# An attention group in a fused vision-text layer: two weight squares of ScalarE placed behind the softmax, and their sums in the next group

## The chip, the cores and the metric

The kernel runs on one core of a Trainium2 chip. The metric is the device time of one execution, in microseconds (us). Engines: TensorE (PE in the profile; PEld are its weight loads), VectorE (DVE), ScalarE (ACT), GpSimd (POOL) and SyncE (SP, which issues most DMAs). Each engine runs its own queue of instructions in order; they wait for each other by semaphores.

## What is computed

One layer on 32 images with 77 text tokens each, all in float32. Cut to what matters:

```
h = concat(cls, patches(x) @ W_emb + b_emb) + pos, txt      # 32 x 114 tokens, 192 wide
n = layernorm(h)
q, k, v = split(n @ W_qkv + b_qkv)
h = h + softmax(q k^T / sqrt(192)) v
n = layernorm(h)
gate scores = sqrt(softplus(n @ gate_w)); top 2 of 8 experts, by scores + gate_bias
h = h + shared_expert(n) + sum of the 2 chosen experts(n)
expert(n) = (silu(min(n @ W1, 10)) * clip(n @ W3, -10, 10)) @ W2   # 192 -> 768 -> 192
```

## The kernel before

The program has three stages. First the patches are embedded. Then comes attention, in 8 groups of 4 images (NG = 8, G = 4). The last stage, two thirds of the time, is the expert network, which the change doesn't touch.

**Weights.** Float32 matrices are used as a high and a low part in float16. There are 9 weight sets (the shared expert and 8 experts) of three matrices, called units: m = 0 (W1), 1 (W3) and 2 (W2). A unit is prepared in these steps:

- SyncE loads it into one of three float32 buffers (`stage`, buffer m for unit m), once the low part of the same unit of the set before has been made (`load_unit`, L343 to L347).
- ScalarE squares it and sums each row (`unit_sq`, L661): the *square*. It waits for the load.
- TensorE adds the sums of all rows by a product with ones (`norm`, L890) into bank 2 or 3: the *sum*.
- VectorE makes a power-of-two scale from the sum (`scales`, L1168 to L1173): the *scale step*. It releases `w_scale`.
- ScalarE writes the scaled *high part* (`unit_hi`, L652), which releases `w_hi`.
- The *low part* is the scaled matrix less the high part: on GpSimd for unit 0 (`unit_lo`, three passes, L504 to L507), on VectorE for units 1 (L1182, L1187) and 2 (L1182).

Two sets are prepared ahead of attention, the other seven in groups 0 to 6, one in each (`set_at`, `unit_at`).

**A group.** The work of group g stands in loops over g in each engine's queue, written out by hand (ScalarE from L736, TensorE from L971, VectorE from L1288, GpSimd from L533, SyncE from L403). The chain through them:

1. TensorE forms a query product of 2 x 5 matrix products (L981 to L985), ScalarE copies it out (L743).
2. TensorE forms V in two halves of 10 small products (L1003 to L1007), in banks 2 and 3. VectorE evacuates both (L1308). The first sum of the set stands behind V.
3. TensorE transposes the next group's normalised activations (L955), then the probabilities of the group before, then forms the scores (L1022, L1023), which releases `s_full`.
4. ScalarE copies the transposed activations out twice (L728, L729, for both halves of the width), also after `s_full`. It copies the transposed probabilities (L762) and computes the exponentials (L766, 4 of them), after VectorE's row maxima (L1318).
5. TensorE forms the context products of the group before (L1038). VectorE adds them to h (L1332), takes statistics (L1194, L1198), normalises the next activations (L1203, L1212) and, after GpSimd's reciprocal roots (L513, L515), the results of the second layernorm (L1203, L1299), which ScalarE copies out again transposed (L774, L776).

Banks 2 and 3 are used in turn by V, the sums and the context products. The list `VC` says in which order, and `vc_bank` makes TensorE wait until VectorE has read the use before the last.

In ScalarE's queue the squares and high parts stand between these steps, and in VectorE's queue the low part of unit 1 stands ahead of the V evacuation:

```
for k in set_at(g - 1):
    unit_lo(3 * k + 1)
if g < NG:
    for a in range(2):
        n = VCNO["v", g, a]
        dve.wait_ge(vc_full, n + 1)
```

Of the kernel before, what the change touches and what calls it, by code (L numbers as in the profile page):

```python
# [16 lines left out]
def early_fusion_layer(nc: bass.Bass, x, txt, w_emb, b_emb, pos, cls, w_qkv, b_qkv, gate_w, gate_bias,  # L17
# [57 lines left out]
    with ctx:  # L75
# [210 lines left out]
        def unit_at(g, m):  # L286
            return [3 * k + m for k in set_at(g)] if g >= 0 else []
# [25 lines left out]
        VC = []  # L313
        for g in range(NG + 1):
            if g < NG:
                VC += [("v", g, 0), ("v", g, 1)]
                VC += [("b", u) for m in range(2) for u in unit_at(g, m)]
            if g >= 1:
                VC += [("c", g - 1, 0), ("c", g - 1, 1)]
            VC += [("b", u) for u in unit_at(g, 2)]  # L320
        VCNO = {u: n for n, u in enumerate(VC)}

        RANK_BANK = 6 + RANK_STEP % 2
# [321 lines left out]
        def _(act):  # L645
# [10 lines left out]
            def unit_sq(u):  # L656

                e, m = UNITS[u]
                act.wait_ge(stage_in[u % NST], stage_full(u))
                n, at, q = UCOLS[m], w_at(e, m), 4 * (u // 3 % 2) + m  # L660
                act.activation(W16[:, at:at + n].bitcast(BF16), stage[:, u % NST, 0:n], ACT.Square,  # L661
                               accum_out=squares[:, q:q + 1]).then_inc(w_sq, 1)
# [73 lines left out]
            for g in range(NG + 3):  # L736
                if g < NG:
                    if g >= 1:
                        act.wait_ge(s_full, g)
                    for m, n in enumerate((DM, DT + 1)):  # L740
                        act.wait_ge(qk_full, 2 * g + m + 1)
                        act.wait_ge(a_inv, 2)
                        act.activation(tq[0:n, m, :], banks[0:n, m, 0:G * T], ACT.Identity, scale=ascale[0:n, 1:2],  # L743
                                       bias=tbias[0:n, m:m + 1]).then_inc(qk_free, 1)
                if g >= 3:
                    bank = use_ready(act, "gate", g - 3)
                    act.activation(logits[0:T, (g - 3) * G * NE:(g - 2) * G * NE], banks[0:T, bank, 0:G * NE],
                                   ACT.Copy, scale=1.0 / XSC).then_inc(tr_free, 1)
                for u in unit_at(g, 0):
                    unit_sq(u)  # L750
                for u in unit_at(g - 1, 2):
                    unit_hi(u)
                if g + 1 < NG:
                    xn_evac(g + 1)
                for u in unit_at(g, 1):
                    unit_sq(u)
                    unit_hi(u - 1)
                if 1 <= g <= NG:
                    bank = use_ready(act, "p", g - 1)
                    if g >= 2:  # L760
                        act.wait_ge(vc_full, VCNO["c", g - 2, 1] + 1)
                    act.activation(probT[0:T, :], banks[0:T, bank, 0:G * T], ACT.Copy).then_inc(tr_free, 1)  # L762
                if g < NG:
                    act.wait_ge(max_ready, g + 1)
                    for s in range(G):
                        act.activation(prob[0:T, s * T:(s + 1) * T], banks[0:T, 4, s * T:(s + 1) * T], ACT.Exp,  # L766
                                       bias=negmax[0:T, s:s + 1],
                                       accum_out=rowsum[0:T, G * (g % 2) + s:G * (g % 2) + s + 1]).then_inc(exp_done, 1)
                for u in unit_at(g, 2):
                    unit_sq(u)  # L770
                    unit_hi(u - 1)
                if 2 <= g < NG + 2:
                    bank = use_ready(act, "sm", g - 2)
                    act.activation(xsT[:, 0, :], banks[:, bank, 0:G * T], ACT.Copy).then_inc(tr_free, 1)  # L774
                    bank = use_ready(act, "st", g - 2)
                    act.activation(xsT[0:DT, 1, :], banks[0:DT, bank, 0:G * T], ACT.Copy).then_inc(tr_free, 1)  # L776

            act.wait_ge(e_abs, 1)
            act.activation(rt[1][0:T, :], rt[0][0:T, :], ACT.Exp).then_inc(e_exp, 1)
# [55 lines left out]
        def _(pe):  # L835
# [135 lines left out]
            for g in range(NG + 3):  # L971
                if g < NG:
# [4 lines left out]
                    for m, (n, at) in enumerate(((DM, 0), (DT + 1, DM))):  # L977
# [5 lines left out]
                        pe.matmul(dst, m_lo[:, at:at + n], xh[:, 0, :], start=False, stop=False)  # L983
                        pe.matmul(dst, m_tl[:, at:at + n], xh[:, 1, :], start=False, stop=False)
                        pe.matmul(dst, m_tl[:, at:at + n], xl[:, 1, :], start=False, stop=True).then_inc(qk_full, 1)  # L985
                for u in unit_at(g - 1, 2):
                    norm(u, 1)
                if g >= 3:
                    pe.wait_ge(tr_free, TRNO["st", g - 3] + 1)
# [36 lines left out]
                if 2 <= g < NG + 2:  # L1026
                    pe.wait_ge(xs_ready, g - 1)
                    transposes("sm", g - 2, lambda s: xs[0:T, g % 2, s, 0:DM], DM)
                    transposes("st", g - 2, lambda s: xs[0:T, g % 2, s, DM:D], DT)
                for u in unit_at(g, 1):  # L1030
                    norm(u, 1)
                if 1 <= g <= NG:
                    pe.wait_ge(tr_free, TRNO["p", g - 1] + 1)
                    for a in range(2):
                        bank = vc_bank("c", g - 1, a)
                        for s in range(2):
                            b = 2 * a + s
# [111 lines left out]
        def _(dve):  # L1149
# [138 lines left out]
            for g in range(NG + 2):  # L1288
# [4 lines left out]
                if 2 <= g:  # L1293
# [3 lines left out]
                        dve.wait_ge(tr_full, TRNO["st", g - 4] + 1)  # L1297
                    link(normalise(g - 2, lambda s: xs[0:T, g % 2, s, 0:D], mv2, rstd2))
                    dve.tensor_copy(xs[0:T, g % 2, :, D:DX], xs[0:T, g % 2, :, DM:D]).then_inc(xs_ready, 1)  # L1299
                for u in unit_at(g - 1, 2):  # L1300
                    scales(u, 1)
                for k in set_at(g - 1):
                    unit_lo(3 * k + 1)
# [12 lines left out]
                if g < NG:  # L1316
                    dve.wait_ge(s_full, g + 1)
                    dve.tensor_reduce(negmax[0:T, :], banks[0:T, 4, 0:G * T].rearrange("p (s k) -> p s k", s=G),  # L1318
                                      axis=AX.X, op=ALU.max, negate=True).then_inc(max_ready, 1)
                for u in unit_at(g, 1):  # L1320
                    scales(u, 1)
                if 1 <= g <= NG:
                    dve.wait_ge(exp_done, G * g)
                    r = G * ((g - 1) % 2)
# [314 lines left out]
```

## Time and profile before

| | us |
|---|---|
| median of 3 runs | 913.14 |
| lowest and highest | 910.18, 913.92 |
| the profiled execution | 911.49 |
| its span, first to last instruction | 909.4 |
| busy: TensorE, VectorE, ScalarE, GpSimd | 734.4, 548.3, 415.8, 428.9 |

The profile's page covers the whole span in forty slices; attention lies between about 100 and 296 us. The chain of waits on the page ends in the last stage and tells 4% of the span. The attention stage is read from the timelines of each engine, where a row gives start, duration, engine, line, operation, tiles, how many instructions are merged in it, and in brackets how long the engine stood idle before it and what released it.

### The profile page before, as it was taken

What the parts mean: (1) busy time and instruction counts of PE and PEld (TensorE: products, weight loads), DVE (VectorE), ACT (ScalarE), POOL (GpSimd) and SP (SyncE); (2) the same over time, 40 slices, a digit from 0 to 9 for tenths busy, and PEclk for the clock granted to TensorE, in tenths of its full rate; (3) what the DMA queues carried; (4) which work ended last, traced back from release to release, by engine and by line L of the source; (5) the groups of instructions that cost most, each with busy time, mean ns of one, the idle gap of its engine ahead of it and who ended that gap; (6) DMA issues with size and microseconds to landing.
All of it is one profiled execution on the core that took longest, in us unless ns stands there. A gap on an engine that the chain in (4) does not pass through costs nothing. (4 is left out here: it accounts for less than half of the span.)

```text
span 909.4 us, 18747 instructions
## 1 busy us (share of the span) xinstructions
PE 734.4 (81%) x6126; PEld 630.1 (69%) x6127; DVE 548.3 (60%) x1059; ACT 415.8 (46%) x717; POOL 428.9 (47%) x424
## 2 busy tenths in 40 slices
PE   3789555867787687998726999999999999999992
PEld 2455434656676466887625998888888888888892
DVE  2154555565554799985523776766666667666671
ACT  2531355666662233444313555554555455554551
POOL 2200434444331144888873555555555555555541
PEclk9958566577786699999967999999999999999997
DMA  9730232444442111222212222222222222222325
GB/s 211 197 95 1 70 96 72 121 133 131 131 130 81 42 29 25 43 38 37 18 16 50 43 43 40 45 40 40 44 43 44 46 40 45 40 40 41 61 29 145
DMA packets 50644, 60.01 MB, mean 66 GB/s; under 512 B 7699, under 2 KB 42959, under 8 KB 50543
## 3 DMA queue, kind: packets, MB, share of 16 engines
q1 hardware_dynamic: 30527, 39.59, 15.4%
q0 software_dynamic: 20080, 19.92, 14.4%
q8 instruction: 23, 0.38, 0.2%
q14 instruction: 14, 0.11, 0.0%
HBM read 42.38 MB, written 19.84 MB: 68 GB/s over the span
## 5 line engine op out<-in xcount | busy, mean ns | idle before, releaser
L576 POOL DMA_INDIRECT acc<-arena x72 | 126.8, 1761 | 133.6 <-DMA acc<-arena 99.3
L1539 DVE SCALAR_TENSOR_TENSOR arena<-arena,bscale 128x512 f16<-128x512 f32 x141 | 106.1, 753 | 136.1 <-ACT arena L813 135.8
L1073 PE MATMUL banks<-arena,W 128*128 128x256 f16 x612 | 169.1, 276 | 21.4 <-DVE arena L1511 10.6
L813 ACT ACTIVATE arena<-arena,bscale 128x512 f16<-128x512 f32 x153 | 110.3, 721 | 158.7 <-DVE arena L1527 158.6
L1074 PE MATMUL banks<-arena,W 128*128 128x256 f16 x612 | 168.7, 276 | 0.0
L1075 PE MATMUL banks<-arena,W 128*128 128x256 f16 x612 | 168.7, 276 | 0.0
L1076 PE MATMUL banks<-arena,W 128*128 128x256 f16 x612 | 168.6, 276 | 0.0
L1077 PE MATMUL banks<-arena,W 128*128 128x256 f16 x612 | 168.5, 275 | 0.0
L1093 PE MATMUL banks<-W,arena 128*128 (+1 forms) x612 | 151.6, 248 | 13.0 <-ACT arena L793 9.3
L1095 PE MATMUL banks<-W,arena 128*128 (+1 forms) x612 | 151.6, 248 | 0.0
L1094 PE MATMUL banks<-W,arena 128*128 (+1 forms) x612 | 151.6, 248 | 0.0
L804 ACT ACTIVATE arena<-banks,bscale 128x512 f32<-128x512 f32 x153 | 104.6, 683 | 96.7 <-PE banks L1077 96.7
L1523 DVE TENSOR_SCALAR arena<-banks,bscale 128x512 f32<-128x512 f32 x153 | 123.3, 806 | 11.2 <-PE banks L1077 10.8
L1527 DVE SCALAR_TENSOR_TENSOR arena<-arena 128x512 f32<-128x512 f32 x153 | 107.8, 705 | 17.6 <-ACT arena L804 0.7
L590 POOL DMA_INDIRECT arena<-xrows,arena x72 | 73.7, 1024 | 40.6 <-POOL arena L584 29.6
L608 POOL DMA_INDIRECT slot_table<-pairs,arena x64 | 78.7, 1230 | 19.5 <-issue 19.2
L1073 PEld LDWEIGHTS banks<-arena,W 128*128 (+1 forms) x612 | 60.5, 99 | 32.5 <-DVE arena L1511 9.7
L1093 PEld LDWEIGHTS banks<-W,arena 128*128 128x128 f16 x612 | 60.0, 98 | 18.2 <-ACT arena L793 6.7
L1076 PEld LDWEIGHTS banks<-arena,W 128*128 (+1 forms) x612 | 60.4, 99 | 7.8
L1075 PEld LDWEIGHTS banks<-arena,W 128*128 (+1 forms) x612 | 60.5, 99 | 7.7
L1077 PEld LDWEIGHTS banks<-arena,W 128*128 (+1 forms) x612 | 60.4, 99 | 7.5
L1074 PEld LDWEIGHTS banks<-arena,W 128*128 (+1 forms) x612 | 60.5, 99 | 5.8
(230 smaller groups left out, 1259.7 us busy)
## 6 DMA issues: line engine op xcount, KB each, us to landing
arena<-in_L_ffn_w SPq DMA_DIRECT2D x16, 384.0 KB, 3.2
arena<-in_L_ffn_w SPq DMA_DIRECT2D x32, 192.0 KB, 4.0
arena<-in_L_ffn_w SPq DMA_DIRECT2D x8, 576.0 KB, 5.4
arena<-xrows SPq DMA_DIRECT2D x14, 256.0 KB, 2.7
W<-in_x SPq DMA_DIRECT2D x6, 576.0 KB, 11.6
acc<-arena POOLq DMA_DIRECT2D x15, 192.0 KB, 4.1
out<-acc SPq DMA_DIRECT2D x1, 2496.0 KB, 10.3
xrows<-arena SPq DMA_DIRECT2D x8, 308.0 KB
```

What stands on the lines that cost most here:

```text
L576: pool.indirect_dma_start(out=acc, out_offset=IO(sidx[:, SUB * q + u:SUB * q + u + 1], 0), in_=ysb[:, q, u, :], in_offset=None, compute_op ...
L813: act.activation(hhi[:, r, :], act_h[:, n_of(c, r) % 2, :], ACT.Copy, scale=bscale[:, 3, ds(c + 2 * i, 1)]).then_inc(hhi_ready, 1)
L1073: pe.matmul(dst, hi, xT[:, q, 0, :], start=True, stop=False)
L1074: pe.matmul(dst, hi, xT[:, q, 1, :], start=False, stop=False)
L1075: pe.matmul(dst, lo, xT[:, q, 0, :], start=False, stop=False)
L1076: pe.matmul(dst, tails, xT[:, q, 2, :], start=False, stop=False)
L1077: mm = pe.matmul(dst, tails, xT[:, q, 3, :], start=False, stop=True)
L1093: pe.matmul(dst, hhi[:, r, cols], hi, start=first, stop=False)
L1094: pe.matmul(dst, hlo[:, r, cols], hi, start=False, stop=False)
L1095: mm = pe.matmul(dst, hhi[:, r, cols], lo, start=False, stop=last)
L1523: dve.tensor_scalar(act_h[:, q, :], banks[:, 2 + q, 0:HW_], bscale[:, 1, p], bscale[:, 2, p], ALU.min, ALU.max).then_inc(clamp_ready, 1)
L1527: dve.scalar_tensor_tensor(act_h[:, q, :], act_s[:, q, :], SILU_LIMIT, act_h[:, q, :], ALU.min, ALU.mult).then_inc(hid_ready, 1)
```

## The change

On ScalarE the second square and the first high part move from ahead of the copy of the probabilities to behind the exponentials. The second high part moves from behind the third square to the next group, where it stands behind the next set's first square, together with the third. The third square moves behind the copies of the second layernorm. On TensorE and VectorE the sum and the scale step of the second unit move to the next group, ahead of those of the third. `VC` follows. Nothing is added or left out.

```
@@ the list VC
-                VC += [("b", u) for m in range(2) for u in unit_at(g, m)]
+                VC += [("b", u) for u in unit_at(g, 0)]
             if g >= 1:
                 VC += [("c", g - 1, 0), ("c", g - 1, 1)]
-            VC += [("b", u) for u in unit_at(g, 2)]
+            VC += [("b", u) for m in (1, 2) for u in unit_at(g, m)]
@@ ScalarE
                 for u in unit_at(g, 0):
                     unit_sq(u)
-                for u in unit_at(g - 1, 2):
+                for u in unit_at(g - 1, 1) + unit_at(g - 1, 2):
                     unit_hi(u)
                 if g + 1 < NG:
                     xn_evac(g + 1)
-                for u in unit_at(g, 1):
-                    unit_sq(u)
-                    unit_hi(u - 1)
...
-                for u in unit_at(g, 2):
+                for u in unit_at(g, 1):
                     unit_sq(u)
                     unit_hi(u - 1)
...
+                for u in unit_at(g, 2):
+                    unit_sq(u)
@@ TensorE
-                for u in unit_at(g - 1, 2):
+                for u in unit_at(g - 1, 1) + unit_at(g - 1, 2):
                     norm(u, 1)
...
-                for u in unit_at(g, 1):
-                    norm(u, 1)
@@ VectorE
-                for u in unit_at(g - 1, 2):
+                for u in unit_at(g - 1, 1) + unit_at(g - 1, 2):
                     scales(u, 1)
...
-                for u in unit_at(g, 1):
-                    scales(u, 1)
```

ScalarE's queue before, from the second square of one group to the next group's first square. L661 are squares (1536 columns for units 0 and 1, 1152 for unit 2), L652 high parts, L762 the copy of the probabilities, L766 the exponentials; `stage_in` are the loads.

```order
L661 ACTIVATE W,arena<-arena 128x1536 [waits tr_free,stage_in1]
L652 ACTIVATE W<-arena,wscale 128x1536 [waits w_scale]
L762 ACTIVATE arena<-banks 114x456 [waits vc_full,tr_full]
L766 ACTIVATE arena<-banks,arena 114x114 [waits max_ready]
L766 ACTIVATE arena<-banks,arena 114x114 x3
L661 ACTIVATE W,arena<-arena 128x1152 [waits stage_in2]
L652 ACTIVATE W<-arena,wscale 128x1536 [waits w_scale]
L774 ACTIVATE xsT<-banks 128x456 [waits tr_full]
L776 ACTIVATE xsT<-banks 64x456 [waits tr_full]
...
L747 ACTIVATE logits<-banks 114x32 [waits tr_full]
L661 ACTIVATE W,arena<-arena 128x1536 [waits stage_in0]
L652 ACTIVATE W<-arena,wscale 128x1152 [waits w_scale]
```

The same place now (L759, L763, L771 and L773 are L762, L766, L774 and L776 before):

```order
L759 ACTIVATE arena<-banks 114x456 [waits tr_free,vc_full,tr_full]
L763 ACTIVATE arena<-banks,arena 114x114 [waits max_ready]
L763 ACTIVATE arena<-banks,arena 114x114 x3
L661 ACTIVATE W,arena<-arena 128x1536 [waits stage_in1]
L652 ACTIVATE W<-arena,wscale 128x1536 [waits w_scale]
L771 ACTIVATE xsT<-banks 128x456 [waits tr_full]
L773 ACTIVATE xsT<-banks 64x456 [waits tr_full]
L661 ACTIVATE W,arena<-arena 128x1152 [waits stage_in2]
...
L747 ACTIVATE logits<-banks 114x32 [waits tr_full]
L661 ACTIVATE W,arena<-arena 128x1536 [waits stage_in0]
L652 ACTIVATE W<-arena,wscale 128x1536 [waits w_scale]
L652 ACTIVATE W<-arena,wscale 128x1152 [waits w_scale]
```

The second high part (1536 columns) now stands behind the next group's first square, the one with `stage_in0`.

VectorE's queue now, from the second layernorm's last copy to the V evacuation (L1305, L1308 before):

```order
L1296 COPY arena<-arena 114x4x64 [waits dve_link]
L1165 TENSOR_SCALAR arena<-banks 128x1 [waits vc_full]
L1168 TENSOR_SCALAR wscale<-arena 128x1 [waits dve_link]
L1170 TENSOR_SCALAR winv<-arena 128x1
L1165 TENSOR_SCALAR arena<-banks 128x1 [waits vc_full]
L1168 TENSOR_SCALAR wscale<-arena 128x1 [waits dve_link]
L1170 TENSOR_SCALAR winv<-arena 128x1
L1179 SCALAR_TENSOR_TENSOR W<-arena,wscale,W 128x768 [waits w_hi]
L1184 SCALAR_TENSOR_TENSOR W<-arena,wscale,W 64x768
L1305 SCALAR_TENSOR_TENSOR arena<-banks,arena 114x384 [waits vc_full] x2
```

Before, one scale step (three rows) stood there; the second stood between the row maxima and the reciprocals. The low part with `w_hi` and the V evacuation keep their places.

## Rows read from the trace of the kernel before

**Rows 1.** Timeline of ScalarE: marks 0 and 6, of seven (start, us, engine, line ...)

```profile
116.03 0.55 ACT L728 ACTIVATE arena<-banks 128x456 f32<-128x456 f32 x1 [5.39 <-PE banks L1023]
...
253.85 0.55 ACT L728 ACTIVATE arena<-banks 128x456 f32<-128x456 f32 x1 [2.71 <-PE banks L1023]
```

**Rows 2.** Timeline of ScalarE, from mark 4 at 209.49

```profile
209.49 0.55 ACT L728 ACTIVATE arena<-banks 128x456 f32<-128x456 f32 x1 [6.17 <-PE banks L1023]
...
211.70 1.48 ACT L661 ACTIVATE W<-arena 128x1536 bf16<-128x1536 f32 x1
...
213.18 1.56 ACT L652 ACTIVATE W<-arena,wscale 128x1536 f16<-128x1536 f32 x1
214.64 0.53 ACT L762 ACTIVATE arena<-banks 114x456 f32<-114x456 f32 x1
215.07 0.34 ACT L766 ACTIVATE arena<-banks,arena 114x114 f32<-114x114 f32 x1
...
216.40 1.18 ACT L661 ACTIVATE W<-arena 128x1152 bf16<-128x1152 f32 x1
...
225.00 1.48 ACT L661 ACTIVATE W<-arena 128x1536 bf16<-128x1536 f32 x1 [2.03 <-DMA arena<-in_L_ffn_w]
```

**Rows 3.** Timeline of TensorE, same group: the context products

```profile
215.22 2.91 PE L1038 MATMUL banks<-arena 114*114 114x192 f32 x8 [1.31 <-ACT arena L762]
```

**Rows 4.** Timeline of VectorE, same group

```profile
220.42 1.22 DVE L1203 TENSOR_SCALAR W<-h,arena 114x192 f32<-114x192 f32 x4
...
224.80 0.15 DVE L1168 TENSOR_SCALAR arena<-banks 128x1 int32<-128x1 int32 x1
...
225.24 1.01 DVE L1182 SCALAR_TENSOR_TENSOR W<-arena,wscale,W 128x768 f16<-128x768 f32 x1
...
227.32 1.14 DVE L1308 SCALAR_TENSOR_TENSOR arena<-banks,arena 114x384 f32<-114x384 f32 x2
```

**Rows 5.** Timeline of GpSimd, same group

```profile
214.84 1.55 POOL L504 TENSOR_SCALAR arena<-arena,wscale 128x1536 f32<-128x1536 f32 x1 [2.15 <-ACT W L652]
...
218.10 1.54 POOL L507 TENSOR_TENSOR W<-arena,W 64x768 f16<-64x768 f32 x1
220.66 0.19 POOL L513 TENSOR_SCALAR arena<-arena 114x4 f32<-114x4 f32 x1 [1.02 <-DVE arena L1198]
```

**Rows 6.** Timelines of SyncE and ScalarE: loads of unit 0, first square of group 4

```profile
195.90 0.36 SPq L343 DMA_DIRECT2D arena<-in_L_ffn_w  x1
...
200.60 1.48 ACT L661 ACTIVATE W<-arena 128x1536 bf16<-128x1536 f32 x1 [1.32 <-DMA arena<-in_L_ffn_w]
...
219.66 0.36 SPq L343 DMA_DIRECT2D arena<-in_L_ffn_w  x1
```

**Rows 7.** Timelines of VectorE and GpSimd, group 0

```profile
120.96 3.83 DVE L1203 TENSOR_SCALAR W<-h,arena 114x192 f32<-114x192 f32 x4
...
121.38 1.66 POOL L504 TENSOR_SCALAR arena<-arena,wscale 128x1536 f32<-128x1536 f32 x1 [2.16 <-ACT W L652]
```

**Rows 8.** TensorE, first sum to mark: timeline; stretches (us, busy by engine, PEclk, DMA, GB/s)

```profile
133.16 0.59 PE L890 MATMUL banks<-arena,onesf 128*128 128x1 f32 x2 [4.06 <-ACT W L661]
...
228.08 0.56 PE L890 MATMUL banks<-arena,onesf 128*128 128x1 f32 x2 [1.49 <-DVE arena L1308]
...
133.20:139.30 6.10, 6.03 (x30) 5.75 (x30) 1.80 (x5) 1.09 (x2) 0.00 (x0) 0.50 0.54 135
228.10:233.30 5.20, 5.18 (x30) 5.00 (x30) 2.06 (x5) 0.00 (x0) 0.00 (x0) 0.60 0.82 237
250.60:253.80 3.20, 3.17 (x30) 3.04 (x30) 2.11 (x5) 0.54 (x1) 0.00 (x0) 1.00 0.85 261
```

**Rows 9.** Timelines of GpSimd, VectorE and ScalarE, group 7

```profile
265.02 0.20 POOL L513 TENSOR_SCALAR arena<-arena 114x4 f32<-114x4 f32 x1 [1.02 <-DVE arena L1198]
...
268.28 1.01 DVE L1182 SCALAR_TENSOR_TENSOR W<-arena,wscale,W 128x768 f16<-128x768 f32 x1
...
273.40 0.36 ACT L766 ACTIVATE arena<-banks,arena 114x114 f32<-114x114 f32 x1 [3.28 <-DVE arena L1318]
```

## The prediction

> **What bounds the kernel now.** The page's own chain of waits ends in the last stage, which the change doesn't touch. So I went to the attention stage, by the timelines of each engine. I count from the mark of a group: the start of the first copy of the next group's transposed activations (L728), which waits until this group's score products are done. Marks 0 and 6 are 137.82 us apart [rows 1]: six periods, 22.97 us on average. All but the first and last of these groups repeat one pattern; I take the group with its mark at 209.49.
>
> ScalarE does in a row [rows 2]: four copies (+0 to +2.21), second square (+2.21), first high part (+3.69), copy of the transposed probabilities (+5.15), four exponentials (+5.58), third square (+6.91). The context products on TensorE wait for that copy and start 0.58 after it, at +5.73 [rows 3]. VectorE follows with context sums, statistics and two normalisations, then takes the second low part at +15.75 and evacuates V at +17.83 [rows 4]. TensorE then forms the first sum, the transposes and the scores, and the next mark is reached. That is the ring that bounds now: 17.83 us to the V evacuation, then a TensorE stretch that depends on its clock.
>
> Beside it runs a second ring with little slack. GpSimd starts the first low parts 1.66 after the first high part starts and needs 4.80 [rows 5]; the buffer is then free, SyncE issues the next load [rows 6], and the first square of the next group waits for it until 225.00, +15.51 [rows 2]. Now nobody on the first ring needs that square soon: what VectorE needs at +15.75 is the second high part, done in the group before.
>
> **The change, part by part.** No arithmetic is added or removed; each of the seven weight sets keeps three squares, three high parts and its sums. Four moves:
>
> 1. Copy and exponentials go ahead of the second square and first high part. The copy starts 1.48 + 1.46 = 2.94 us earlier, at +2.21, and the context products at most as much [rows 2, 3]. That is the gain, if the rest of the first ring can follow.
>
> 2. The first high part starts at 2.21 + 0.43 (copy) + 1.33 (exponentials) + 1.48 (second square) = +5.45, 1.76 later than at +3.69 [rows 2]. GpSimd's three passes start at +7.11. VectorE's normalisation of the next activations, earlier by move 1, now falls beside them. The nearest case is group 0: GpSimd's first pass took 1.66 instead of 1.55, VectorE's four instructions 3.83 instead of 1.22 [rows 4, 5, 7]. I take 4.80 + 0.11 = 4.91; GpSimd ends at +12.02. VectorE loses 2.6, but even held until +12.02 it has its copy, statistics and second normalisation (4.4 us from 220.42 to 224.80, less the 1.22 of the first) done near +15, and what follows waits longer anyway.
>
> 3. The second high part moves behind the next group's first square, in ScalarE's queue. That square waits for a load which waits for GpSimd. Issue to square takes 4.70 to 5.34 in six loads, the ends in [rows 6], mean 5.06; with 0.02 for the issue the square starts at 12.02 + 5.08 = +17.10, takes 1.48, and the second high part starts at +18.58. VectorE's low part can start 1.66 after it (as GpSimd's does [rows 2, 5]), at +20.24, and the V evacuation 2.08 later [rows 4], at +22.32. Its place in VectorE's queue, ahead of the V evacuation, has not changed, so V, the first sum, the transposes and scores on TensorE all wait. It was at +17.83: 4.49 later. The two rings have become one.
>
> 4. The sums of the second and third square move to the next group's beginning. On TensorE the second leaves a place in front of the context products, where it cost a part of move 1. On VectorE it adds one scale step, 0.44 (224.80 to 225.24 in the same group's other step), ahead of the low part, at about +15, and the wait until +20.24 hides it. The banks alternate, so the two V products now wait for these two scale steps, near +15.5 and +16; two stretches of ten small products are done by +20. Hidden too; without that cover they would cost up to 2 us a group. SyncE's queue is the same: the load of the second matrix goes out with the V evacuation and is wanted some 11 us later; that of the third follows the row stores and is wanted some 9 after them. GpSimd's queue is the same.
>
> **TensorE's stretch.** The first sum starts 0.76 after the V evacuation. From there to the mark it was 6.10 us at a granted clock of 0.50 (1.2 GHz) in group 1, after 4.06 us of TensorE standing idle; 5.20 at 0.60, after 1.49; 3.20 at 1.00 (2.4 GHz) in group 6 [rows 8]. Bounds 3.20 and 6.10. After the change TensorE stands idle from about +19 to +23, nearest to the first case: I take 6.10.
>
> **Sum.** Period: 22.32 + 0.76 + 6.10 = 29.18. The first has no copy of probabilities, 28.75. Six: 28.75 + 5 x 29.18 = 174.65 instead of 137.82: **+36.8**. Of these about 29 come from the new waits and 8 from the slower clock in the stretch.
>
> Group 7 has no weight square, so there the high parts wait only for their scales: GpSimd's reciprocal roots start at +12.1; from them to VectorE's scales done is 265.02 to 268.28, 3.26; then 1.66 for the high part: low part at +17.0 from mark 6, and the exponentials 5.12 later as now (268.28 to 273.40), +22.1 instead of +19.55 [rows 1, 9]: **+2.6**. What follows is unchanged, and no later stage waits on anything but the end of this one.
>
> Together +39.4. The profiled execution took 911.49 us (span 909.4), so 950.9; the median of the runs shown, 913.14, is 1.65 above it. I say **951**.
>
> **Rivals.**
>
> A. *The softmax ring stays the bound: faster.* If the second high part were ready when VectorE comes to it (2.94 earlier than now, +12.8), each of six periods would lose up to 2.94: 911.5 - 17.6 = 894. It decides at the first square: it would have to start by about +9.7, and GpSimd, which frees its buffer, ends at +12.02. For it speaks that ScalarE waits 2.03 for that load now [rows 2] and the scores don't suffer; against it the order of ScalarE's queue. 5%.
>
> B. *TensorE keeps its clock.* The five stretches of groups 2 to 6 were 6.10, 3.20, 5.20, 5.20, 3.20, mean 4.58. If they stay so, 5 x 1.52 = 7.6 less: 943; all at 3.20, 14.5 less: 936. For it: the level changed from group to group now, with much the same work. Against it: after 4.06 of idling all of the stretch was slow. 22%. The Trainium skill (TensorE: Matmul & The Clock Gate, Part 1) says that the half rate is the default and activity releases it; by it a longer wait per period keeps the low level and the sum stays 951.
>
> C. *GpSimd and VectorE hold each other longer.* GpSimd is now on the ring. If each of its three passes waits for one VectorE instruction of 1.22 / 4 = 0.31 us [rows 4], that is 0.9 a period, 5.5 in all: 956; with all loads at 5.34, 958. For it: VectorE's 3.83 [rows 7]. Against it: there GpSimd itself lost only 0.11. 10%. The Trainium skill (SBUF — State Buffer, Who interferes with whom) says that the port pair is locked for a whole instruction by whoever issues first; by it VectorE, once ahead, blocks each pass once, and the sum would be this case's.
>
> D. *The two cancel.* Move 3's wait and move 1's gain would have to be equal to within 4.5 us over six periods; the first costs 4.49 a period with the gain of the second already in it. 3%.
>
> **How the numbers follow.** The forecast has 60%, its own range 947 to 955 (all six loads at 4.70 or 5.34 give -2.2 or +1.7; the scale of the runs the rest). B reaches down to 936, C to 958; with 2 us for runs against the profiled one, **936 to 960** leaves out A, D and little more. Faster by over 0.5% (4.6 us, about what a measurement of this kernel can tell from no change) 0.05, within 0.03, slower 0.92.
>
> **What would show it.** Right: marks 29 us apart; ScalarE idle for a load about 5 us before each first square, after the exponentials' block; VectorE idle several us before the second low part, released by ScalarE; GpSimd's idle time before its reciprocal roots, 1.02 [rows 5], gone; granted clock in the stretch 0.50. Context products about 3 us after the mark. Wrong: if VectorE finds the second high part ready, or the marks stay under 24 us apart, my ring is not the bound. If the marks are 26 to 27 apart and the stretch short, it is B; if GpSimd's passes take over 5.5, C.

## The result, and the profile after

| | before | after |
|---|---|---|
| median of 4 runs | 911.66 | 946.8 |
| lowest and highest | 910.15, 913.92 | 944.76, 949.68 |
| the profiled execution | 911.49 | 945.45 |
| its span | 909.4 | 943.4 |

The changed kernel takes 1.0386 times as long (95% interval 1.0344 to 1.0427). The two profiled executions lie 33.96 us apart. Of the experiments' executions one is left out of every figure, one of 3858.71 us of the kernel before without GpSimd's third pass. I count again from the marks. ScalarE's timeline after:

```profile
116.10 0.55 ACT L728 ACTIVATE arena<-banks 128x456 f32<-128x456 f32 x1 [5.39 <-PE banks L1022]
...
201.98 0.55 ACT L728 ACTIVATE arena<-banks 128x456 f32<-128x456 f32 x1 [7.80 <-PE banks L1022]
...
204.25 0.55 ACT L759 ACTIVATE arena<-banks 114x456 f32<-114x456 f32 x1 [0.18 <-PE banks L954]
...
206.02 1.50 ACT L661 ACTIVATE W<-arena 128x1536 bf16<-128x1536 f32 x1
...
207.48 1.59 ACT L652 ACTIVATE W<-arena,wscale 128x1536 f16<-128x1536 f32 x1
...
218.79 1.48 ACT L661 ACTIVATE W<-arena 128x1536 bf16<-128x1536 f32 x1 [4.22 <-DMA arena<-in_L_ffn_w]
...
220.27 1.56 ACT L652 ACTIVATE W<-arena,wscale 128x1536 f16<-128x1536 f32 x1
...
230.43 0.55 ACT L728 ACTIVATE arena<-banks 128x456 f32<-128x456 f32 x1 [7.46 <-PE banks L1022]
...
285.81 0.55 ACT L728 ACTIVATE arena<-banks 128x456 f32<-128x456 f32 x1 [6.75 <-PE banks L1022]
...
307.94 0.36 ACT L763 ACTIVATE arena<-banks,arena 114x114 f32<-114x114 f32 x1 [2.20 <-DVE arena L1315]
```

Marks 0 and 6 are 169.71 us apart instead of 137.82 [rows 1], 28.29 a period. Group 7, from mark 6 to its exponentials, takes 22.13 instead of 19.55 [rows 1, 9]. So of the 33.96 us 31.89 lie in the six periods, 2.58 in group 7, and the rest of the program is 0.5 shorter. In the group with its mark at 201.98 the copy of the probabilities starts at +2.27 instead of +5.15. The context products follow it at +2.91 instead of +5.73 [rows 3]: move 1 did what it says. Then the ring takes over. The timelines of TensorE, GpSimd, SyncE and VectorE follow in this order.

```profile
204.89 2.87 PE L1035 MATMUL banks<-arena 114*114 114x192 f32 x8
```

```profile
209.18 1.55 POOL L504 TENSOR_SCALAR arena<-arena,wscale 128x1536 f32<-128x1536 f32 x1 [4.00 <-ACT W L652]
...
212.43 1.54 POOL L507 TENSOR_TENSOR W<-arena,W 64x768 f16<-64x768 f32 x1
...
214.06 0.20 POOL L513 TENSOR_SCALAR arena<-arena 114x4 f32<-114x4 f32 x1
```

```profile
214.00 0.36 SPq L343 DMA_DIRECT2D arena<-in_L_ffn_w  x1
```

```profile
210.05 4.33 DVE L1200 TENSOR_SCALAR W<-h,arena 114x192 f32<-114x192 f32 x4
...
216.09 1.22 DVE L1200 TENSOR_SCALAR arena<-h,arena 114x192 f32<-114x192 f32 x4
...
217.55 0.15 DVE L1165 TENSOR_SCALAR arena<-banks 128x1 int32<-128x1 int32 x1
...
221.86 1.02 DVE L1179 SCALAR_TENSOR_TENSOR W<-arena,wscale,W 128x768 f16<-128x768 f32 x1 [3.35 <-ACT W L652]
...
223.94 1.14 DVE L1305 SCALAR_TENSOR_TENSOR arena<-banks,arena 114x384 f32<-114x384 f32 x2
```

Read them as one chain: high part 207.48, GpSimd's passes 209.18 to 213.97, load issued 214.00, first square 218.79, second high part 220.27, low part 221.86, V evacuation 223.94. That is +21.96 from the mark, instead of +17.83 [rows 4]. VectorE, ready after its two scale steps near 218.5, stands idle 3.35 us for a high part. GpSimd goes on to the reciprocal roots without the 1.02 of idling that it had [rows 5].

The waits of the stretch from 116 to 290 us (waiting instruction, releaser, total us, times, longest):

```profile
ACT W L661 <- DMA arena<-in_L_ffn_w: 34.5, 6, 7.9
PE banks L889 <- DVE arena L1305: 31.4, 6, 12.8
DVE W L1179 <- ACT W L652: 29.2, 6, 11.1
```

In the same stretch of before, from 116 to 254, the first of these was 14.1 us in 7, the second 8.0 in 5, and the third did not occur. TensorE's first sum waits because VectorE evacuates V late. VectorE is late because ScalarE wrote the second high part late, and ScalarE because of the load. (All three longest values fall in the first of the six periods.)

The stretches from TensorE's first sum to the next mark (us, busy of PE, PEld, DVE, ACT, POOL, granted clock, DMA share, GB/s), to be held against [rows 8]:

```profile
138.90:144.80 5.90, 5.90 (x30) 5.73 (x30) 2.07 (x5) 0.00 (x0) 0.00 (x0) 0.52 0.86 226
168.00:173.10 5.10, 5.05 (x30) 4.88 (x30) 2.09 (x6) 0.01 (x1) 0.00 (x0) 0.62 0.83 228
195.90:202.00 6.10, 6.03 (x30) 5.78 (x30) 2.10 (x6) 0.02 (x1) 0.00 (x0) 0.50 0.75 228
224.70:230.40 5.70, 5.69 (x30) 5.52 (x30) 2.08 (x5) 0.00 (x0) 0.00 (x0) 0.54 0.73 224
253.00:257.90 4.90, 4.83 (x30) 4.68 (x30) 2.13 (x5) 0.00 (x0) 0.00 (x0) 0.65 0.77 230
280.80:285.80 5.00, 4.97 (x30) 4.79 (x30) 2.07 (x5) 0.00 (x0) 0.00 (x0) 0.63 0.80 247
```

A granted clock of 0.50 is the low level (1.2 GHz) and 1.00 the high one (2.4 GHz). In the third row the clock is at the low level throughout, in the others for most of the stretch. From 3.2 to 6.1 before (mean 4.84), the stretches are now 4.9 to 6.1 us, mean 5.45.

Split at the start of the first sum, the six periods of before are 108.8 us up to it and 29.0 from it to the mark. After, it is 137.0 and 32.7. So of the 31.9 us **28.2 come from the new wait, with move 1's gain already in it, and 3.7 from the stretches at a lower granted clock**.

### The profile page after: what moved, and what is told of

The parts are those of the page before. It is cut to its first block and busy times, and to the rows that moved or that the text cites. A ratio compares the mean times of both kernels' runs of the same rounds, so it can differ in the third digit from the quotient of the medians.

```text
span 943.4 us, 18747 instructions
## 1 busy us (share of the span) xinstructions
PE 742.8 (79%) x6126; PEld 640.8 (68%) x6127; DVE 562.4 (60%) x1059; ACT 415.5 (44%) x717; POOL 427.5 (45%) x424
## 5 line engine op out<-in xcount | busy, mean ns | idle before, releaser
L1070 PE MATMUL banks<-arena,W 128*128 128x256 f16 x612 | 169.1, 276 | 21.5 <-DVE arena L1506 10.7
L608 POOL DMA_INDIRECT slot_table<-pairs,arena x64 | 79.0, 1234 | 19.5 <-issue 19.2
```

Source lines behind the costliest of these rows:

```text
L1070: pe.matmul(dst, hi, xT[:, q, 0, :], start=True, stop=False)
```

## Experiments

The theory: ScalarE's queue ties two rings into one (load, square, second high part, low part, V, scores, softmax, first high part, GpSimd, load), and the length of that ring sets the period. Its rivals: the later first high part alone does it; the clock does; or GpSimd and VectorE delaying each other. Ratios are to the kernel before, timed together with it.

### One move at a time

On the kernel before, only moves 1 and 2: second square and first high part behind the exponentials, the second high part where it was.

```
@@ ScalarE, kernel before
-                for u in unit_at(g, 1):
-                    unit_sq(u)
-                    unit_hi(u - 1)
                 if 1 <= g <= NG:
...
+                for u in unit_at(g, 1):
+                    unit_sq(u)
+                    unit_hi(u - 1)
                 for u in unit_at(g, 2):
```

> The kernel before, with the copy of the probabilities and the exponentials moved ahead of the second square and first high part; the second high part stays in its own group, sums and scale steps stay where they were. Theory (the late second high part joins GpSimd, the load and the scores into one ring): the high part is ready at about +10 from the mark, long before VectorE needs it. The second sum still stands ahead of the context products, which now start at +6.1 instead of +5.73, so about 0.4 us a period is lost: 912 to 916 us, marks about 23 us apart. Rival (moving the softmax ahead delays GpSimd's low part by 1.76 us and makes it collide with VectorE, and this is the cost): most of the 34 us stays, 935 to 947 us.

Measured: **921.67**, ratio 1.0102 (1.0074 to 1.0131). That is in neither range: a fourth of the loss is there without the second high part's move, where I had expected next to nothing. TensorE's timeline names the reason, in the group with its mark at 212.57:

```profile
218.25 0.59 PE L890 MATMUL banks<-arena,onesf 128*128 128x1 f32 x2 [2.57 <-ACT W L661]
```

The second sum still stands in front of the context products in TensorE's queue. It waits for the square that now comes after the exponentials, so the context products start at +6.13, 0.40 later than before. The softmax came first on ScalarE alone. The V evacuation falls at +18.66, 0.83 later than in [rows 4] (of which 0.46 is VectorE's next normalisation beside GpSimd, 1.68 instead of 1.22), and group 7 is 1.7 longer. So the rival has a small part of the loss.

The other half, on the kernel before: only the second high part moves (move 3).

```
@@ ScalarE, kernel before
-                for u in unit_at(g - 1, 2):
+                for u in unit_at(g - 1, 1) + unit_at(g - 1, 2):
                     unit_hi(u)
...
                 for u in unit_at(g, 2):
                     unit_sq(u)
-                    unit_hi(u - 1)
```

> The kernel before, with the second high part alone moved behind the next group's first square. Theory: GpSimd ends at +10.2, the square starts at +15.2, the high part at +16.7, the V evacuation at +20.4 instead of +17.83; with the TensorE stretch as measured in the changed kernel (6.1 to 6.9 with the step to the first sum) the marks are 26.5 to 27.3 apart: 933 to 938 us. Rival (the delay and collision of GpSimd is the cost): GpSimd is not later here, so no difference, 910 to 914 us.

Measured: **938.57**, ratio 1.0282 (1.0260 to 1.0304). One high part put behind one square costs 25 of the 35 us, with the softmax, the first high part and GpSimd where they were. VectorE's timeline, mark at 196.43:

```profile
214.52 1.02 DVE L1181 SCALAR_TENSOR_TENSOR W<-arena,wscale,W 128x768 f16<-128x768 f32 x1 [2.25 <-ACT W L652]
...
216.60 1.14 DVE L1307 SCALAR_TENSOR_TENSOR arena<-banks,arena 114x384 f32<-114x384 f32 x2
```

The V evacuation is at +20.17, where +20.4 was expected, after a wait for the high part that was not there before. Over the six periods 19.2 us are added ahead of the first sums, and 7.4 in the stretches behind them, which all took 6.0 to 6.1.

### The order inside the ring

The changed kernel, with the second high part ahead of the next first square: only the order of two instructions of ScalarE differs.

```
@@ ScalarE, changed kernel
+                for u in unit_at(g - 1, 1):
+                    unit_hi(u)
                 for u in unit_at(g, 0):
                     unit_sq(u)
-                for u in unit_at(g - 1, 1) + unit_at(g - 1, 2):
+                for u in unit_at(g - 1, 2):
                     unit_hi(u)
```

> The changed kernel, with the second high part ahead of the next group's first square instead of behind it. Theory: the high part no longer waits for the load, only for its scale, which is there at +15.9; low part at +17.6, V evacuation at +19.7 instead of +22.1: 2.3 us a period less, 14 in all, 930 to 934 us. If the order against the square doesn't matter (the scale is late anyway), 944 to 949 us.

Measured: **929.76**, ratio 1.0177 (1.0153 to 1.0202): 17 us back, about half of the loss. ScalarE's timeline now shows the high part waiting for VectorE's scale instead of the load:

```profile
231.41 1.58 ACT L652 ACTIVATE W<-arena,wscale 128x1536 f16<-128x1536 f32 x1 [4.04 <-DVE wscale L1170]
```

From the second period to the fifth V is evacuated at +19.69 to +19.75, as expected, and in the sixth at +19.08. What is left over +17.83 is the scale step, high part and low part in a row, because the second sum stands in the next group.

Another way to take VectorE out of the ring: the low part behind the V evacuation.

```
@@ VectorE, changed kernel
-                for k in set_at(g - 1):
-                    unit_lo(3 * k + 1)
                 if g < NG:
...
+                for k in set_at(g - 1):
+                    unit_lo(3 * k + 1)
                 for u in unit_at(g, 0):
```

> The changed kernel, with VectorE's second low part moved behind the V evacuation (ahead of the first scale step). Theory: V no longer waits for the high part; the first sum waits for V's second product and the first square, both done near +19.5, instead of +22.9: about 3 us a period less, 17 in all, 926 to 933 us; VectorE's idle time before L1179 moves off the ring. If the bound were elsewhere (GpSimd's later end for the normalisations), 943 to 949 us.

Measured: **921.05**, ratio 1.0094 (1.0070 to 1.0119), faster than I expected. From the second period on TensorE's V products run straight into the first sum, and the stretch behind it took 3.2 to 3.4 us. In the first period, where the sum waited 6.64 us for its square, it took 5.0. Against the changed kernel the six periods lose 17.5 us ahead of the first sums, the 17 that I expected, and 11.2 in the stretches. The windows view of one:

```profile
227.60:230.90 3.30, 3.23 (x32) 3.05 (x30) 2.82 (x6) 1.79 (x3) 0.00 (x0) 0.98 0.00 0
```

VectorE's low part no longer holds V. But another load does. In the same group the third square starts at 218.81 after 3.31 us of waiting for its load, TensorE's sum behind it at 220.12 after 6.52 us idle, and V stands behind that sum in TensorE's queue. V's first half is evacuated at 226.28, +19.42.

### The length of the ring

If the ring sets the period, a cut anywhere in it comes back in each period, and the same cut in the kernel before is worth little. In the first such pair GpSimd's third pass is left out for the sets made in groups (their low part stays incomplete).

```
@@ GpSimd, unit_lo; in the changed kernel and in the kernel before
-                link(pool.tensor_tensor(W16[:, at + 2 * FI:at + 3 * FI], src[:, 0:FI], W16[:, at:at + FI], ALU.subtract))
-                tail = W16[64:128, at + FI:at + 2 * FI]
-                pool.tensor_tensor(tail, src[64:128, FI:2 * FI], tail, ALU.subtract).then_inc(w_lo, 1)
+                last = pool.tensor_tensor(W16[:, at + 2 * FI:at + 3 * FI], src[:, 0:FI], W16[:, at:at + FI], ALU.subtract)
+                if u < 3 * SETS_EMB:
+                    link(last)
+                    tail = W16[64:128, at + FI:at + 2 * FI]
+                    last = pool.tensor_tensor(tail, src[64:128, FI:2 * FI], tail, ALU.subtract)
+                last.then_inc(w_lo, 1)
```

The changed kernel with this cut:

> The changed kernel, with GpSimd's low part of the first unit cut to two of its three passes in groups 0 to 6 (the low part of that unit's last 64 rows is left out, its output is not the reference's). Theory: GpSimd is on the ring, so its 1.62 us come off every period: load, first square and second high part 1.62 earlier, 6 x 1.62 = 9.7 less than the changed kernel, 935 to 939 us. Rival (VectorE's normalisations or the scores bound the period, the load wait is beside it): 944 to 949 us.

Measured: **938.53**, ratio 1.0276 (1.0249 to 1.0303), V evacuations at +20.48 to +20.97, mean 20.76, 1.3 earlier than the mean of 22.07 without the cut. So most of the pass comes back in each period, but not all: issue to square took 5.17 to 5.43 in its six loads, mean 5.30 instead of 4.99. In the profiled execution (940.85, the slowest of its four) marks 0 and 6 come only 4.8 us closer, as the stretches took 35.8 us together instead of 32.7. The kernel before with this cut:

> The same cut in the kernel before (same part left out). Theory: GpSimd is not on its ring (1.02 us idle before its reciprocal roots, VectorE reads them later still), so no difference in groups 2 to 5; group 1, where the first sum waited for the first square, may gain up to 1.6: 910 to 914 us. If GpSimd bound that kernel too, 902 to 905 us.

Measured: **910.25**, ratio 0.9969 (0.9952 to 0.9986). The same pass is worth about 8 us in one and 3 in the other. In the kernel before, the V evacuations of the second to sixth period stay within 0.01 us of where they were, +17.83 in four of them. Only the first sum of the first period, which waits there for the first square, comes 1.7 earlier.

The second cut is in the load, in the changed kernel. The loads of unit 0 of the sets made in groups leave out the two transfers that bring the last 64 rows, so 384 KB come in one transfer instead of 768 KB in three, and those rows hold the set before's data.

```
@@ SyncE, load_unit (and the count that stands for a full buffer)
-                    for part in range(2):
+                    for part in range(2 if m or u < 3 * SETS_EMB else 0):
                         sp.dma_start(stage[64 * part:64 * part + 64, u % NST, FI:2 * FI], src[DM:D, :]).then_inc(done, 16)
```

> The changed kernel, with the load of the first unit in groups 0 to 6 cut from 768 KB in three transfers to 384 KB in one (the last 64 rows keep older data, the output is not the reference's). Theory: the load is on the ring; issue to square falls from about 5 us to between 3 and 4, and the period with it: 1 to 2 us each, 936 to 941 us. Rival (the load wait is beside the ring): 944 to 949 us.

Measured: **935.13**, ratio 1.0240 (1.0210 to 1.0270). From issue to square it took 2.90 to 3.10 us in six loads, mean 3.0 instead of 4.99. ScalarE's timeline shows one (the issue is at 204.41):

```profile
207.34 1.48 ACT L661 ACTIVATE W<-arena 128x1536 bf16<-128x1536 f32 x1 [2.93 <-DMA arena<-in_L_ffn_w]
```

Six times 1.98 is 11.9 us, and the six V evacuations come 11.9 us earlier together. Marks 0 and 6 are 156.30 apart, 13.4 less than the changed kernel's 169.71, the rest being shorter stretches. What the load loses the period loses.

### The softmax first without the ring

Can move 1's gain be kept? The first high part goes directly behind the copy of the probabilities, ahead of the exponentials, so GpSimd starts early. The second high part goes back to its own group, behind the third square. The second sum stands behind the context products. Only the third unit is finished in the next group.

```
@@ ScalarE, changed kernel
-                for u in unit_at(g - 1, 1) + unit_at(g - 1, 2):
+                for u in unit_at(g - 1, 2):
                     unit_hi(u)
...
+                for u in unit_at(g, 0):
+                    unit_hi(u)
                 if g < NG:
...
                 for u in unit_at(g, 1):
                     unit_sq(u)
-                    unit_hi(u - 1)
...
                 for u in unit_at(g, 2):
                     unit_sq(u)
+                    unit_hi(u - 1)
@@ TensorE: norm(u, 1) of unit_at(g, 1) behind the context products of group g - 1
@@ VectorE: scales(u, 1) of unit_at(g, 1) behind group_stats(g - 1, mv2, mv2_ready)
```

> A version made from the theory: ScalarE copies the probabilities first, then makes the first high part (so GpSimd starts at about +4.3 instead of +5.35 in the kernel before and +7.2 in the changed one), then the exponentials, the second square, the second layernorm's copies, the third square and the second high part in the same group. The second sum stands behind the context products and its scale step behind VectorE's second statistics. Theory: the context products start near +3, the V evacuation at about +15.1 to +15.6 instead of +17.83, GpSimd ends at +9.2 and the load is back at +14.3: 2.3 to 2.7 us a period less than before, 893 to 902 us. Rival (a softmax ahead of the weight work costs by itself, by VectorE and GpSimd meeting and by TensorE's clock): 912 us or more.

Measured: **903.85**, ratio 0.9912 (0.9878 to 0.9946), faster than both kernels. The context products start at +2.87, GpSimd at +4.39, and the low part finds its high part written, at 215.61, +13.78. I had expected 893 to 902. VectorE's timeline, same group (mark at 201.83):

```profile
215.61 1.01 DVE L1183 SCALAR_TENSOR_TENSOR W<-arena,wscale,W 128x768 f16<-128x768 f32 x1
...
219.18 0.62 DVE L1309 SCALAR_TENSOR_TENSOR arena<-banks,arena 114x384 f32<-114x384 f32 x1 [1.52 <-PE banks L1008]
220.78 0.62 DVE L1309 SCALAR_TENSOR_TENSOR arena<-banks,arena 114x384 f32<-114x384 f32 x1 [0.98 <-PE banks L1008]
```

VectorE would be ready for V at +15.8, but here the bound has passed to TensorE. Its query, gate and V products, which in the kernel before and the changed one end under cover of VectorE's low part, end after that. The granted clock was 0.61 in the window from 203 to 225 us. So it went in two of the six periods; in the others VectorE evacuates V when it comes to it, at +15.8 in the second and fourth.

### The clock of TensorE's stretch

For the profiled execution of each kernel, the six periods split at the start of the first sum (us). It separates the wait from the stretch that depends on the clock:

| | up to the first sums | stretches | marks 0 to 6 |
|---|---|---|---|
| before | 108.8 | 29.0 | 137.8 |
| changed | 137.0 | 32.7 | 169.7 |
| before, softmax first on ScalarE | 115.0 | 29.5 | 144.5 |
| before, only the second high part late | 128.0 | 36.4 | 164.4 |
| changed, high part ahead of the square | 120.4 | 29.4 | 149.8 |
| changed, low part behind V | 119.5 | 21.5 | 141.0 |
| changed, GpSimd two passes | 129.2 | 35.8 | 165.0 |
| changed, smaller load | 125.1 | 31.2 | 156.3 |
| softmax first, no ring | 102.4 | 26.5 | 128.8 |

The first column follows the edits. The second moves by up to 15 us. What follows the exponentials of group 7 took 635.5 to 641.4 us in these executions, so the marks tell more than the totals here.

Three kernels fill idle time of TensorE with products whose results nobody reads. First the changed kernel: 30 of them between V and the first sum, into bank 4, whose scores have been used by then. They end before the V evacuation that the sum waits for.

```
@@ TensorE, changed kernel, ahead of the first sum
+                if unit_at(g, 0):
+                    if g >= 1:
+                        pe.wait_ge(exp_done, G * g)
+                    for _ in range(30):
+                        pe.matmul(banks[:, 4, 0:128], ident16[:, :], ones16[:, :], start=True, stop=True)
                 for u in unit_at(g, 0):
                     norm(u, 1)
```

> The changed kernel, with 30 products of constants (128x128, 128 columns, result never read) on TensorE between V and the first sum in groups 0 to 6, where it now stands idle 3.3 to 4.3 us. Theory (the idle time before it keeps the clock low in the stretch from the first sum to the mark): granted clock in the stretch rises from 0.50 to 0.65 towards 1.0, the stretch falls from 5.4 to 3.2 to 4 us, 8 to 13 us in all: 934 to 939 us. Rival (the clock in the stretch doesn't depend on that idle time): 945 to 950 us, or more if the products hold back the first sum.

Measured: **936.27**, ratio 1.0249 (1.0211 to 1.0286). The V evacuations stay at +21.7 to +22.4. The stretches behind them:

```profile
166.60:171.40 4.80, 4.80 (x30) 4.63 (x30) 2.06 (x5) 0.00 (x0) 0.00 (x0) 0.64 0.87 236
194.40:197.60 3.20, 3.17 (x30) 2.99 (x30) 2.07 (x5) 0.00 (x0) 0.00 (x0) 1.00 0.84 266
220.10:223.30 3.20, 3.17 (x30) 2.99 (x30) 2.07 (x5) 0.00 (x0) 0.00 (x0) 1.00 0.81 241
246.30:249.50 3.20, 3.15 (x30) 2.96 (x30) 2.05 (x6) 0.02 (x1) 0.00 (x0) 1.00 0.87 269
```

The same 30 products that took 4.9 to 6.1 now take 3.2 in three groups of six, at full clock (1.00, 2.4 GHz). Marks 0 and 6 are 162.51 apart, 7.2 less, all of it in the stretches. TensorE did more work and the kernel is some 10 us faster by the medians, 6 by the profiled executions (939.38 against 945.45). The Trainium skill (TensorE: Matmul & The Clock Gate, Part 1) has the half rate as the default that activity releases; the rows agree in direction, though the three other stretches still took 5.71, 4.87 and 4.87.

The same with 12 products in the kernel before:

> The kernel before, with 12 such products at the same place, where it stands idle 1.2 to 2 us. Theory: the stretches of 6.1 and 5.2 us in groups 2, 4 and 5 fall towards 3.2: 3 to 6 us in all, 906 to 910 us. Rival: 911 to 914 us.

Measured: **905.26**, ratio 0.9911 (0.9878 to 0.9945). Its profiled execution was the slowest of its five, 912.34, and there the first five stretches took 5.3 to 5.4 us and the sixth 3.2, 29.9 together where the kernel before had 29.0. One of them:

```profile
180.90:186.10 5.20, 5.20 (x30) 5.05 (x30) 2.02 (x5) 0.00 (x0) 0.00 (x0) 0.59 0.78 218
```

So a gain of 8 us was timed, but the only trace is of an execution that had none. The granted clock over the whole was 0.890 to 0.895 in the four faster executions and 0.883 in this one. That the stretches became short in the others fits this and is not shown.

Last, the kernel of the section before with 8 products behind the scores and 12 behind the context products:

> The version with the softmax first and no ring, with 8 such products behind the scores and 12 behind the context products, each where TensorE waits for ScalarE 1 to 2 us. There the query, gate and V products ran at the low clock and V's second half came 1.0 to 1.5 us late for VectorE. Theory: the clock stays up into V, V is in time: 1 to 2 us a period less, 893 to 900 us. Rival: 902 to 906 us.

Measured: **902.05**, ratio 0.9885 (0.9852 to 0.9918), against 0.9912 (0.9878 to 0.9946) without them. The intervals overlap. In its trace V is in time, as expected: +15.79 to +15.85 in the second to fifth period, where two had +17.3. But the stretches took 30.5 us together instead of 26.5, and marks 0 and 6 are 127.9 apart instead of 128.8. Whether the products help here stays open.

## Why the prediction was right, and where it missed

Predicted 951, measured 946.8; for the profiled execution 950.9 against 945.45. Of these 5.4 us 4.9 lie in the six periods and 0.5 behind group 7.

- **What bounds the kernel.** Two rings that become one: shown. Moving one high part behind one square made the wait (938.57). Taking it from there (929.76) gave half of the loss back, taking VectorE's low part out of the chain (921.05) three quarters, part of that by the clock. A cut in GpSimd's passes came back by four fifths and one in the load in full, in each period's V evacuation (938.53, 935.13), while the same cut in GpSimd left V where it was in the kernel before.
- **Move 1.** Context products at +2.91, within the 2.94 allowed. Its gain was swallowed by the wait: right. That moves 1 and 2 cost nothing by themselves holds only beside move 4, as the first experiment shows: with the second sum left in its place the same reordering on ScalarE costs 8 us.
- **Move 2.** GpSimd starts at +7.20 (predicted +7.11). I gave its passes 0.11 extra; they took 4.79, none. VectorE's normalisation lost 3.11 us where 2.6 was said, hidden as said.
- **Move 3.** The V evacuation at +22.02 in the first period and then at 21.85 to 22.40, mean 22.08, against 21.89 and 22.32. The load took 4.99 (5.06). The step is right, its sum 1.1 us too high over six periods.
- **Move 4.** The two scale steps at +15.57 and +16.02, under cover as said.
- **TensorE's stretch: the term that was mis-sized.** I took 6.10 for all six, "nearest to the first case". Measured were 5.96, 5.08, 6.07, 5.72, 4.86 and 5.01, mean 5.45. It is 3.9 of the 4.9 us by which the periods came out short; the slower clock cost 3.7 us, where I had said 8. The reason given, the length of the wait ahead, does not carry the term. In the kernel before, two waits of 1.98 us stood ahead of stretches of 6.07 and 3.22. With the high part ahead of the square, waits of 1.24 or 1.25 stood ahead of stretches of 6.06, 5.02, 3.22, 3.22 and 6.07. After the change waits of 3.3 to 4.3 (12.8 in the first period) stood ahead of 4.9 to 6.1, and with only the second high part moved waits of 3.5 to 4.6 (7.6 in the first) ahead of 6.0 to 6.1. So the wait just ahead is not what decides alone, and what does stays open. The term should have been a spread between 3.2 and 6.1. That the wait left the stretches nearer the upper end was in part luck.
- **Group 7.** +22.13 from mark 6 against +22.1.

Of the rivals, A (the softmax ring stays the bound) and D (wait and gain cancel) fell: marks 28 apart, VectorE waiting for the high part. B was right in direction: the clock was between its cases and mine. C fell: GpSimd's passes stayed at 4.79 us, and the +5.5 us of that rival did not come. VectorE paid, 4.33 us for 1.22 of work. Who pays differs from place to place, as two pairs of rows from VectorE's and GpSimd's timelines show, the second from before the first mark:

```profile
210.76 1.71 DVE L1200 TENSOR_SCALAR W<-h,arena 114x192 f32<-114x192 f32 x1
210.81 1.54 POOL L505 TENSOR_TENSOR W<-arena,W 128x768 f16<-128x768 f32 x1
```

```profile
101.47 0.99 DVE L1179 SCALAR_TENSOR_TENSOR W<-arena,wscale,W 128x768 f16<-128x768 f32 x1
101.65 2.21 POOL L507 TENSOR_TENSOR W<-arena,W 64x768 f16<-64x768 f32 x1
```

By the Trainium skill (SBUF — State Buffer, Who interferes with whom) of two instructions that both need the port pair shared by VectorE and GpSimd the one issued first has it to its end, and the other is blocked. The second pair agrees: VectorE had begun 0.18 us earlier, and GpSimd's pass took 2.21 instead of 1.54. The first does not: VectorE's instruction is recorded 0.05 us ahead of the pass, and took 1.71 where one alone takes 0.37. Whether the recorded starts keep the order of issue so closely, no run here shows.

## What to carry to other kernels

When an instruction moves later in an in-order queue, look at the wait that stands ahead of it at its new place, and follow who waits for the moved instruction. If that chain comes back to what the wait is for, the ring that bounded and one that had slack become one, and its length is the period. Here a high part of 1.5 us behind a square that waits for a load cost 25 us by itself, and beside it the gain on the chain that had bounded disappeared. To put urgent work first, move the others behind it by the least that does it, and in every queue that they pass, since the sum left in front of the context products took back what ScalarE's new order gave.

## What the runs showed of the hardware

- **Unused products that make a kernel faster.** Thirty products nobody reads, put into a wait of 3.3 to 4.3 us, took three stretches of small dependent products from 4.9 to 6.1 us down to 3.2 (granted clock 1.00 instead of 0.50 to 0.65), and the kernel from 1.0386 to 1.0249 of before. Run straight on from V without them, the stretch was 3.2 to 3.4 each time. In the one trace of the kernel before with 12 such products the stretches took 29.9 us together instead of 29.0, so the effect does not come each time.
- **Beside each other, one of VectorE and GpSimd pays.** Four of VectorE's instructions took 4.33 us instead of 1.22 beside GpSimd's three passes, and the passes took 4.79 us (4.80 before the change). Elsewhere in the same trace a pass took 2.21 instead of 1.54, beside an instruction of VectorE that had begun 0.18 us earlier.
- **Half the load, three fifths of the time.** From issue to square 768 KB in three transfers took 4.99 us, 384 KB in one 3.0, each a mean of six. Bytes and number of transfers changed together, so which of them did it is not shown.
